# Four batches of 128-wide Hadamard products, from fp32 products to two passes on high and low parts

## The chip, the cores and the metric

The kernel runs on one core of a Trainium2 chip. Its engines work side by side, each through its own queue in order: PE (matmuls; PEld is its weight load), DVE (VectorE), ACT (ScalarE), POOL (GpSimd), and SP, which here issues DMAs. The metric is the device time of one execution in microseconds (us), the median of several runs; lower is better. One further execution was taken by the hardware profiler; all rows come from that one.

## The reference

One transformer layer with modulation, on x of (4, 512, 512): attention, then a feed-forward part whose inputs go through Walsh-Hadamard transforms (`fwht`). Cut to what matters here:

```python
h = _layernorm(x, axis=-1) * (1 + cb) + sb
x = x + gb * _L0_ffn_ref(h, ...)
# in _L0_ffn_ref:
x = fwht(x * SU_ug) / SCALE              # rows of 512
x_up = x @ W_up.T * (Wscale_ug[:INTER] * SCALE)
x_gate = x @ W_gate.T * (Wscale_ug[INTER:] * SCALE)
x = jax.nn.silu(x_gate) * x_up
x = fwht(x * SU_dp) / SCALE              # rows of 2048
x = x @ W_down.T * (Wscale_dp * SCALE)
```

## The kernel before

The program has two stages, `stage_attention` and `stage_tail`; the change is in the tail. The tail ends the attention output of batches 2 and 3, normalizes the four batches, transforms them, and then runs the feed-forward part in eight slices of the 2048 inner columns (`NE` = 8, e = 0 to 7), with eight `up_gate` steps (j = 0 to 7, two for each batch) and four `down` blocks, one for each batch, in each slice.

Large products are made in three passes on parts: an operand is split into a high part, its copy to the type fp32r, made by ACT, and a low part, the difference, also fp32r, made by DVE. hi x hi, lo x hi and hi x lo are accumulated in PSUM. The lines are 1417 (attention output), 1478 (`up_gate`) and 1500 (`down`). The Hadamard matrix of 128 (`had`, entries 1 and -1) is stored as fp32r; line 1185 uses it in two passes on the parts of the weights.

The transform of a batch of normalized rows (T = 512 columns, H = 512 in four blocks of 128) has these steps:
- ACT normalizes (`normalize`, line 1565), PE transposes (line 1431), ACT evicts into z with the modulation applied (`evacuate`, line 1576).
- The four blocks are combined by two levels of butterflies: sums on POOL (lines 1869 and 1874), differences on DVE (lines 1679 and 1684). The first level goes from z to z2, the second back to z. The semaphore `fly2` tells that z is done.
- PE multiplies each block with the 128-wide Hadamard matrix (`hadamard_128`, line 1444), as fp32: four products a batch, each with both operands read as fp32. A product shows as two MATMUL records in the trace.
- ACT evicts the high part h2_hi (`transform_hi`, line 1583), DVE the low part h2_lo (`transform_lo`, line 1697), which also frees the bank (`h_free`).

z and z2 of batches 0 and 2 have tiles of their own (z, and tile_b or tile_a); those of batches 1 and 3 lie in the arena.

All of this is woven into the order written out for each engine. For PE: outputs 8 to 11 with the transposes of batch 0, four weight steps, output 12, products of batch 0, output 13, transposes of batch 1, outputs 14 and 15; then, between the `up_gate` steps of the first slice, weight step 4 and the products of batch 1 after (0, 0), transposes of batch 2 after (0, 1), products of batch 2 after (0, 2), transposes of batch 3 after (0, 3), products of batch 3 after (0, 4), and then `down(0)`. `down(0)` waits until all h2_lo are done, as its banks are those of the products.

ACT and DVE have their own order. ACT: `silu` (line 1599) of (0, 0), `normalize(2)`, weight step 4 (line 1554), `transform_hi(1)`. DVE: the activation of (0, 0), the low part of weight step 4 (line 1690), `transform_lo(1)`, the row statistics of batch 3. Ahead of that, DVE goes through weight steps 0 to 3, output 12 (lines 1634 and 1642) and `transform_lo(0)`. For batch 3 DVE has the turn of a raw weight (line 1775) ahead of `transform_lo(3)`.

Of the kernel before, what the change touches and what calls it, by code (L numbers as in the profile page):

```python
# [20 lines left out]
F32 = mybir.dt.float32  # L21
# [5 lines left out]
P = 128  # L27
# [50 lines left out]
def build_program(nc, a, stop=4):  # L78
    ctx = ExitStack()

    def sem(name):
        return ctx.enter_context(nc.semaphore(name))

    def dram(name, shape):
        return nc.dram_tensor(name, shape, F32, kind="Internal").ap()

    with ctx:

        out_gate_d = dram("out_gate_d", (B, H))
        attn_d = dram("attn_d", (B, G, P, T))  # L90
        ga_d = dram("ga_d", (B, 2 * H))
        x1_d = dram("x1_d", (B, NT, P, H))
        wd_d = dram("wd_d", (KB, P, INTER))


        def keep(name, shape, dt=F32):
            return ctx.enter_context(nc.sbuf_tensor(name, shape, dt))

        ident = keep("ident", [P, P])
        had = keep("had", [P, P], F32R)  # L100
        cols = keep("cols", [P, R_N])
        modc = keep("modc", [P, 4, KB, B])
        ffn_scale = keep("ffn_scale", [P, 2, IB])
        neg_half = keep("neg_half", [P, NT])
        bank = [ctx.enter_context(nc.psum_tensor(f"bank{i}", [P, 512], F32)) for i in range(8)]


        pair_w = [keep(f"pair_w_{part}", [P, KB, H], F32R) for part in ("hi", "lo")]

        pair_x = [keep(f"pair_x_{part}", [P, KB, T], F32R) for part in ("hi", "lo")]  # L110
        mod_acc_at = nc.sbuf_base
        mod_acc = keep("mod_acc", [P, H])
        tile_a = keep("tile_a", [P, 4, H])
        tile_b = keep("tile_b", [P, 4, H])


        arena_at = nc.sbuf_base
        arena = keep("arena", [P, 4 * NT, H])
        pair_o = [nc.alloc_sbuf_tensor_at(f"pair_o_{part}", [P, KB, T], F32R, offset=arena_at + i * KB * T * 4)
                  for i, part in enumerate(("hi", "lo"))]  # L120
        gab = keep("gab", [P, 4, H])
        stage_attention(nc, a, sem, bank, dict(
            ident=ident, had=had, cols=cols, modc=modc, ffn_scale=ffn_scale, neg_half=neg_half,
            mod_acc=mod_acc, attn_d=attn_d, wd_d=wd_d, out_gate_d=out_gate_d, tile_a=tile_a, tile_b=tile_b,
            pair_w=pair_w, pair_x=pair_x, arena=arena, pair_o=pair_o, gab=gab, ga_d=ga_d, x1_d=x1_d))
        if stop >= 3:
            h2_hi = keep("h2_hi", [P, KB, B * T], F32R)
            h2_lo = keep("h2_lo", [P, KB, B * T], F32R)
            raw_ug = keep("raw_ug", [P, 2, EB, H])
            raw_dn = keep("raw_dn", [P, KB, EB * P])  # L130
            wd_t_hi = keep("wd_t_hi", [P, H], F32R)
            tensors = dict(
                ident=ident, had=had, cols=cols, modc=modc, neg_half=neg_half, attn_d=attn_d, mod_acc=mod_acc,
                out_gate_d=out_gate_d, x1_d=x1_d, wd_d=wd_d, ffn_scale=ffn_scale, h2_hi=h2_hi, h2_lo=h2_lo,
                tile_a=tile_a, tile_b=tile_b, pair_w=pair_w, pair_x=pair_x, raw_ug=raw_ug, raw_dn=raw_dn,
                arena=arena, pair_o=pair_o, gab=gab, ga_d=ga_d,
                mod_acc_at=mod_acc_at, wd_t_hi=wd_t_hi, slot0=slice_tiles(keep))
            stage_tail(nc, a, sem, bank, tensors)


# [1069 lines left out]
def stage_tail(nc, a, sem, bank, t):  # L1210

    ctx = ExitStack()
    with ctx:  # L1213
# [24 lines left out]
        z = (z_even, t["arena"][:, 0:NT, :]) * 2  # L1238
        z2 = (t["tile_b"][:], t["arena"][:, NT:2 * NT, :], t["tile_a"][:], t["arena"][:, NT:2 * NT, :])


        ACC_AT = (2, 3, 1, 0)

# [20 lines left out]
        def y_place(i):  # L1264
# [3 lines left out]
            if n < 0:  # L1268
# [2 lines left out]

        names = ("x3_loaded gab_loaded x_ready o_psum o_free o_added "
                 "stats_done aggr_done vareps_done rstd_done shift_done normed tr_psum tr_free "
                 "x1_stored1 x1_stored2 x1_stored3 fly1 fly2 h_psum hi_done h_free "
                 "modc_psum modc_chain ug0_loaded dn0_loaded prep0_psum prep0_hi prep0_lo "
                 "ug_loaded dn_loaded turned prep_psum prep_hi prep_lo g_psum u_psum silu_done "
                 "act_done act_hi_done act_split y_psum acc_done og_loaded0 og_loaded1 x1_loaded0 x1_loaded1 "
# [127 lines left out]
        def _(pe):  # L1405
# [27 lines left out]
                    ins.then_inc(s["tr_psum"], 1)  # L1433

            def hadamard_128(b):
                pe.wait_ge(s["fly2"], 2 * b + 2)
                if b == 0:
                    pe.wait_ge(s["prep0_lo"], 2 * EB)
                for kb in range(KB):
                    if b == 1 and kb < 2:  # L1440
                        pe.wait_ge(s["h_free"], 2 + kb + 1)
                    elif b > 1:
                        pe.wait_ge(s["h_free"], (b - 1) * KB + kb + 1)
                    nc.tensor.matmul(h_bank[b][kb][:], t["had"][:].bitcast(F32), z[b][:, kb, :], start=True,  # L1444
                                     stop=True).then_inc(s["h_psum"], 1)

            def weights(steps):
# [102 lines left out]
        def _(act):  # L1550
# [17 lines left out]
            def evacuate(b):  # L1568
# [4 lines left out]
                for kb in range(KB):  # L1573
# [3 lines left out]
                                         bias=t["modc"][:, 2, kb, b:b + 1],  # L1577
                                         scale=t["modc"][:, 3, kb, b:b + 1]).then_inc(s["tr_free"], 1)

            def transform_hi(b):  # L1580
                for kb in range(KB):
                    act.wait_ge(s["h_psum"], b * KB + kb + 1)
                    nc.scalar.activation(t["h2_hi"][:, kb, b * T:(b + 1) * T], h_bank[b][kb][:],
# [41 lines left out]
        def _(dve):  # L1625
# [60 lines left out]
            def weights(steps):  # L1686
                for j in steps:
# [2 lines left out]
                    nc.vector.tensor_tensor(lo, weight_source(j, prep0_bank[j]), hi.bitcast(F32),  # L1690
                                            ALU.subtract).then_inc(s["prep0_lo"], 1)

            def transform_lo(b):
                for kb in range(KB):
                    dve.wait_ge(s["hi_done"], b * KB + kb + 1)
                    cs = slice(b * T, (b + 1) * T)
# [219 lines left out]
```

## Time and profile before

| | |
|---|---|
| time, median of 3 runs | 1013.54 us (1013.46 to 1013.55) |
| profiled execution | 1016.41 us, of it 1014.7 us span from the first to the last instruction |
| PE busy | 964.6 us (95% of the span) |
| DVE, ACT, POOL busy | 681.6, 431.0, 336.9 us |
| mean granted TensorE clock | 0.991 |
| stretch with the four batches' transforms | about 405 to 545 us |

Times in a timeline row are the start from the span's begin and the duration, both in us; in brackets stands the idle time of the engine before it and what ended that. A busy PE isn't PE at its peak, as its matmuls are pipelined: the end of a matmul's record lies some 0.16 us behind the start of the next one's slot. The granted clock is a share of 2.4 GHz.

### The profile page before, as it was taken

The page shows a single profiled execution, that of the slowest core. Times are in us where ns is not written, and L with a number is a line of the kernel's source. Part 1 is how long each engine was busy: PE and PEld are TensorE (multiplying, and loading weights), DVE is VectorE, ACT ScalarE, POOL GpSimd, SP SyncE. Part 2 cuts the span into 40 slices and gives each one's busy share as a digit, 9 for nine tenths or more (in the row PEclk, how much of TensorE's full clock was granted, in tenths as well). Part 3 has the DMA queues.
Part 4 walks back from the last instruction along what each step waited for, and adds up shares of the span by engine and source line. Part 5 has one row for each costly group of instructions (what it writes and reads, how often), then busy time and mean ns, then how long its engine had stood idle before and what let it go on. Part 6 is the DMA issues. An engine that isn't in the chain of part 4 may idle for free.

```text
span 1014.7 us, 15019 instructions
## 1 busy us (share of the span) xinstructions
PE 964.6 (95%) x5337; PEld 722.5 (71%) x5337; DVE 681.6 (67%) x1117; ACT 431.0 (42%) x1028; POOL 336.9 (33%) x445
## 2 busy tenths in 40 slices
PE   5899999999999999888899999999999999999998
PEld 2666666656666666666588888888888888888886
DVE  5778787898787887878564545555545454554787
ACT  3488888888888886336411111111110111111100
POOL 1579588587697766663200000000000000000000
PEclk9999999999999999999999999999999999999999
DMA  7302400511203501531230210212102103000242
GB/s 286 125 1 95 136 12 18 193 43 58 90 12 95 191 29 63 198 83 34 60 61 2 42 21 1 43 21 35 29 1 41 21 1 54 10 1 1 84 138 91
DMA packets 110539, 63.84 MB, mean 63 GB/s; under 512 B 89257, under 2 KB 92141, under 8 KB 108929
## 3 DMA queue, kind: packets, MB, share of 16 engines
q1 hardware_dynamic: 108176, 59.18, 20.9%
q10 hardware_dynamic: 2160, 3.67, 1.0%
q8 instruction: 43, 0.70, 0.3%
q14 instruction: 32, 0.25, 0.1%
q0 software_dynamic: 128, 0.03, 0.0%
HBM read 47.11 MB, written 15.75 MB: 62 GB/s over the span
## 4 chain that ended last, share of the span: by engine, by line
PE 52%; DVE 4%; issue 1%; ACT 1%; POOL 1%; POOLq 0%; DVEq 0%; ACTq 0%
PE bank L1478 32%; PE bank L1500 16%; PE bank L1444 1%; PE bank L1417 1%; DVE stats L1648 1%; PE bank L1185 1%; DVE gab L1754 1%; PE bank L1431 0%; POOL arena L1869 0%; POOLq L1213 0%; POOL z L1874 0%; DVE shift L1659 0%; DVE h_lo L1697 0%; ACT arena L1576 0%; ACT tile_b L1565 0%
## 5 line engine op out<-in xcount | busy, mean ns | idle before, releaser
L1599 ACT ACTIVATE act_f<-bank,ffn_scale 128x512 f32<-128x512 f32 x64 | 44.1, 689 | 390.7 <-PE bank L1478 390.7
L950 DVE TENSOR_REDUCE neg_max<-bank 128x1 f32<-128x512 f32 x256 | 158.7, 681 | 53.0 <-PE bank L514 53.0
L696 ACT ACTIVATE probs<-bank,neg_max 128x512 f32<-128x512 f32 x256 | 174.7, 698 | 13.6 <-DVE neg_max L950 12.9
L1711 DVE SCALAR_TENSOR_TENSOR act_f<-bank,ffn_scale,act_f 128x512 f32<-128x512 f32 x64 | 48.0, 751 | 171.5 <-PE bank L1478 170.9
L677 ACT ACTIVATE probs_t<-bank 128x128 f32<-128x128 f32 (+3 forms) x256 | 106.3, 445 | 46.7 <-PE bank L538 46.4
L538 PEld LDWEIGHTS bank<-ident,probs 128*128 128x128 f32 x640 | 74.5, 141 | 69.7 <-issue 54.7
L538 PE MATMUL bank<-ident,probs 128*128 128x128 f32 x640 | 106.3, 281 | 4.1 <-ACT ht_f L647 2.4
L1108 POOL TENSOR_SCALAR_AFFINE_SELECT probs_t<-probs_t 128x128 f32<-128x128 f32 x256 | 83.0, 334 | 80.8 <-ACT probs_t L677 79.4
L1500 PE MATMUL bank<-wdn_hi,pair_x_hi 128*128 128x512 f32 x256 | 99.9, 390 | 1.5 <-DVE h_lo L1697 1.5
L1478 PE MATMUL bank<-h_hi,wug_hi 128*128 128x512 f32 x256 | 100.6, 393 | 0.0
L1500 PE MATMUL bank<-wdn_lo,pair_x_hi 128*128 128x512 f32 x256 | 99.6, 389 | 0.0
L1478 PE MATMUL bank<-h_hi,wug_lo 128*128 128x512 f32 x256 | 99.6, 389 | 0.0
L1478 PE MATMUL bank<-h_lo,wug_hi 128*128 128x512 f32 x256 | 99.6, 389 | 0.0
L1478 PE MATMUL bank<-h_hi,pair_w_hi 128*128 128x512 f32 x256 | 99.6, 389 | 0.0
L1478 PE MATMUL bank<-h_lo,pair_w_hi 128*128 128x512 f32 x256 | 99.6, 389 | 0.0
L1478 PE MATMUL bank<-h_hi,pair_w_lo 128*128 128x512 f32 x256 | 99.6, 389 | 0.0
L1500 PE MATMUL bank<-wdn_hi,pair_x_lo 128*128 128x512 f32 x256 | 99.6, 389 | 0.0
L1123 POOL TENSOR_TENSOR wdn<-wdn 128x512 f32<-128x512 f32 x64 | 89.9, 1414 | 0.9
L1732 DVE TENSOR_TENSOR arena<-bank,arena 128x512 f32<-128x512 f32 x96 | 66.2, 689 | 34.8 <-PE bank L1500 32.1
L514 PE MATMUL bank<-qk_rot 32*128 32x512 f32 x512 | 73.9, 647 | 12.9 <-ACT probs L696 10.8
L1500 PEld LDWEIGHTS bank<-wdn_hi,pair_x_hi 128*128 128x128 f32 x256 | 48.0, 188 | 13.0 <-issue 2.3
L1478 PEld LDWEIGHTS bank<-h_hi,wug_hi 128*128 128x128 f32 x256 | 48.1, 188 | 10.4 <-issue 0.5
(235 smaller groups left out, 1791.5 us busy)
## 6 DMA issues: line engine op xcount, KB each, us to landing
tile_a<-in_L_attn_x SPq DMA_DIRECT2D x4, 1024.0 KB, 6.7
wdn<-in_L_ffn_W_down SPq DMA_DIRECT2D x4, 1024.0 KB, 4.7
tile_b<-in_L_wmod SPq DMA_DIRECT2D x4, 1024.0 KB, 5.8
wd_d<-wdn SPq DMA_DIRECT2D x4, 1024.0 KB, 9.1
raw_ug<-in_L_ffn_W_up SPq DMA_DIRECT2D x28, 128.0 KB, 2.9
raw_ug<-in_L_ffn_W_gate SPq DMA_DIRECT2D x28, 128.0 KB, 3.2
raw_dn<-wd_d SPq DMA_DIRECT2D x56, 64.0 KB, 2.2
attn_d<-attn_out SPq DMA_DIRECT2D x12, 256.0 KB, 2.0
```

Source lines behind the costliest of these rows:

```text
L514: ins = nc.tensor.matmul(s_bank[h][:], qk_rot[hs, m % 2, 0, q * P:(q + 1) * P], qk_rot[hs, m % 2, 1, :], start=True, stop=True)
L538: ins = nc.tensor.transpose(out[:, j * P:(j + 1) * P], probs[:, uu % HG, j * P:(j + 1) * P], t["ident"][:])
L677: nc.scalar.activation(probs_t[q // 2][:, h, 0:q + 1, q % 2 * P:(q % 2 + 1) * P], turn_bank[TURN["probs", uu] % 2][:, 0:(q + 1) * P].rearr ...
L696: nc.scalar.activation(probs[:, u % HG, :], s_bank[u % HG][:], ACT.Exp, bias=neg_max[:, m % 2, u:u + 1], accum_out=row_sum[:, m % 2, u:u + ...
L950: nc.vector.tensor_reduce(neg_max[:, m % 2, u:u + 1], s_bank[h][:], AX.X, ALU.max, negate=True).then_inc(s["neg_max_done"], 1)
L1108: nc.gpsimd.affine_select(out=v, in_=v, compare_op=ALU.is_ge, fill=0.0, base=0, pattern=[[1, P]], channel_multiplier=-1).then_inc(s["maske ...
L1123: nc.gpsimd.tensor_tensor(w[:, ms, op, ns], v[:, ms, 0, ns], v[:, ms, 1, ns], (ALU.add, ALU.subtract)[op]).then_inc(s["butterfly"], 1)
L1478: ins = nc.tensor.matmul(bk[ib % 2][:], w[:, which, kb, ib * P:(ib + 1) * P], h[:, kb, b * T:(b + 1) * T], start=kb == 0 and n == 0, stop= ...
L1500: ins = nc.tensor.matmul(out[:], x[:, half, ib, ts], w[:, ib, :], start=ib == 0 and n == 0, stop=ib == EB - 1 and n == 2)
L1599: nc.scalar.activation(act_f[:, ib % 2, :], g_bank[ib % 2][:], ACT.Silu, scale=fs[:, 1, e * EB + ib:e * EB + ib + 1]).then_inc(s["silu_don ...
L1711: nc.vector.scalar_tensor_tensor(out=f, in0=u_bank[ib % 2][:], scalar=fs[:, 0, e * EB + ib:e * EB + ib + 1], in1=f, op0=ALU.mult, op1=ALU. ...
L1732: nc.vector.tensor_tensor(acc(b, tt), y[:], acc(b, tt), ALU.add).then_inc(s["acc_done"], 1)
```

## The change

The products of line 1444 are no longer fp32 products. Once the butterfly of a batch is done, ACT copies each block of z into an fp32r tile (`z_hi`, `split_z_hi`), DVE subtracts that from z (`z_lo`, `split_z_lo`), and PE makes two passes, had x z_hi and had x z_lo, accumulated in one bank. `z_hi` lies where z2 was, `z_lo` overwrites z. The splits are called at the head of `transform_hi` and `transform_lo`, so they take the place in ACT's and DVE's queues just ahead of the evictions of the same batch's products. PE waits for the low part of each block (`z_lo_done`) in place of `fly2`.

```diff
--- before.py
+++ after.py
@@ -110,7 +110,9 @@
         pair_x = [keep(f"pair_x_{part}", [P, KB, T], F32R) for part in ("hi", "lo")]
         mod_acc_at = nc.sbuf_base
         mod_acc = keep("mod_acc", [P, H])
+        tile_a_at = nc.sbuf_base
         tile_a = keep("tile_a", [P, 4, H])
+        tile_b_at = nc.sbuf_base
         tile_b = keep("tile_b", [P, 4, H])
 
 
@@ -134,7 +136,8 @@
                 out_gate_d=out_gate_d, x1_d=x1_d, wd_d=wd_d, ffn_scale=ffn_scale, h2_hi=h2_hi, h2_lo=h2_lo,
                 tile_a=tile_a, tile_b=tile_b, pair_w=pair_w, pair_x=pair_x, raw_ug=raw_ug, raw_dn=raw_dn,
                 arena=arena, pair_o=pair_o, gab=gab, ga_d=ga_d,
-                mod_acc_at=mod_acc_at, wd_t_hi=wd_t_hi, slot0=slice_tiles(keep))
+                mod_acc_at=mod_acc_at, wd_t_hi=wd_t_hi, slot0=slice_tiles(keep), tile_a_at=tile_a_at, tile_b_at=tile_b_at,
+                arena_at=arena_at)
             stage_tail(nc, a, sem, bank, tensors)
 
 
@@ -1238,6 +1241,13 @@
         z = (z_even, t["arena"][:, 0:NT, :]) * 2
         z2 = (t["tile_b"][:], t["arena"][:, NT:2 * NT, :], t["tile_a"][:], t["arena"][:, NT:2 * NT, :])
 
+        def parts_at(name, at):
+            return nc.alloc_sbuf_tensor_at(name, [P, KB, T], F32R, offset=at)
+
+        arena_parts = [parts_at(f"z_part{i}", t["arena_at"] + i * KB * T * 4) for i in range(2)]
+        z_lo = (parts_at("z_lo_even", z_at), arena_parts[0]) * 2
+        z_hi = (parts_at("z_hi0", t["tile_b_at"]), arena_parts[1], parts_at("z_hi2", t["tile_a_at"]), arena_parts[1])
+
 
         ACC_AT = (2, 3, 1, 0)
 
@@ -1271,7 +1281,7 @@
 
         names = ("x3_loaded gab_loaded x_ready o_psum o_free o_added "
                  "stats_done aggr_done vareps_done rstd_done shift_done normed tr_psum tr_free "
-                 "x1_stored1 x1_stored2 x1_stored3 fly1 fly2 h_psum hi_done h_free "
+                 "x1_stored1 x1_stored2 x1_stored3 fly1 fly2 z_hi_done z_lo_done h_psum hi_done h_free "
                  "modc_psum modc_chain ug0_loaded dn0_loaded prep0_psum prep0_hi prep0_lo "
                  "ug_loaded dn_loaded turned prep_psum prep_hi prep_lo g_psum u_psum silu_done "
                  "act_done act_hi_done act_split y_psum acc_done og_loaded0 og_loaded1 x1_loaded0 x1_loaded1 "
@@ -1433,7 +1443,6 @@
                     ins.then_inc(s["tr_psum"], 1)
 
             def hadamard_128(b):
-                pe.wait_ge(s["fly2"], 2 * b + 2)
                 if b == 0:
                     pe.wait_ge(s["prep0_lo"], 2 * EB)
                 for kb in range(KB):
@@ -1441,7 +1450,9 @@
                         pe.wait_ge(s["h_free"], 2 + kb + 1)
                     elif b > 1:
                         pe.wait_ge(s["h_free"], (b - 1) * KB + kb + 1)
-                    nc.tensor.matmul(h_bank[b][kb][:], t["had"][:].bitcast(F32), z[b][:, kb, :], start=True,
+                    pe.wait_ge(s["z_lo_done"], b * KB + kb + 1)
+                    nc.tensor.matmul(h_bank[b][kb][:], t["had"][:], z_hi[b][:, kb, :], start=True, stop=False)
+                    nc.tensor.matmul(h_bank[b][kb][:], t["had"][:], z_lo[b][:, kb, :], start=False,
                                      stop=True).then_inc(s["h_psum"], 1)
 
             def weights(steps):
@@ -1577,7 +1588,13 @@
                                          bias=t["modc"][:, 2, kb, b:b + 1],
                                          scale=t["modc"][:, 3, kb, b:b + 1]).then_inc(s["tr_free"], 1)
 
+            def split_z_hi(b):
+                for kb in range(KB):
+                    act.wait_ge(s["fly2"], 2 * b + 2)
+                    nc.scalar.activation(z_hi[b][:, kb, :], z[b][:, kb, :], ACT.Copy).then_inc(s["z_hi_done"], 1)
+
             def transform_hi(b):
+                split_z_hi(b)
                 for kb in range(KB):
                     act.wait_ge(s["h_psum"], b * KB + kb + 1)
                     nc.scalar.activation(t["h2_hi"][:, kb, b * T:(b + 1) * T], h_bank[b][kb][:],
@@ -1690,7 +1707,14 @@
                     nc.vector.tensor_tensor(lo, weight_source(j, prep0_bank[j]), hi.bitcast(F32),
                                             ALU.subtract).then_inc(s["prep0_lo"], 1)
 
+            def split_z_lo(b):
+                for kb in range(KB):
+                    dve.wait_ge(s["z_hi_done"], b * KB + kb + 1)
+                    nc.vector.tensor_tensor(z_lo[b][:, kb, :], z[b][:, kb, :], z_hi[b][:, kb, :].bitcast(F32),
+                                            ALU.subtract).then_inc(s["z_lo_done"], 1)
+
             def transform_lo(b):
+                split_z_lo(b)
                 for kb in range(KB):
                     dve.wait_ge(s["hi_done"], b * KB + kb + 1)
                     cs = slice(b * T, (b + 1) * T)
```

## Rows read from the trace of the kernel before

**Rows 1.** The page: busy time (share, instructions), and the chain that ended last by line.

```profile
PE 964.6 (95%) x5337; PEld 722.5 (71%) x5337; DVE 681.6 (67%) x1117; ACT 431.0 (42%) x1028; POOL 336.9 (33%) x445
...
PE bank L1478 32%; PE bank L1500 16%; PE bank L1444 1%; PE bank L1417 1%; DVE stats L1648 1%; PE bank L1185 1%; DVE gab L1754 1%; PE bank L1431 0%; POOL arena L1869 0%; POOLq L1213 0%; POOL z L1874 0%; DVE shift L1659 0%; DVE h_lo L1697 0%; ACT arena L1576 0%; ACT tile_b L1565 0%
```

**Rows 2.** Windows by stage: length, busy time of each engine (instructions), granted clock, DMA.

```profile
405.00:545.00 140.00, 124.66 (x580) 92.87 (x579) 97.79 (x150) 49.93 (x78) 46.94 (x25) 0.98 0.31 79
545.00:1014.00 469.00, 464.97 (x2051) 384.34 (x2049) 263.49 (x415) 64.10 (x104) 0.00 (x0) 1.00 0.16 34
```

**Rows 3.** Chain that ended last, in order of time: start, us, what.

```profile
437.67 5.10 PE bank L1444 x8
...
480.63 5.40 PE bank L1444 x8
...
513.44 5.44 PE bank L1478 x24
```

**Rows 4.** Timeline of PE around the four groups of products.

```profile
437.67 1.19 PE L1444 MATMUL bank<-z,had 128*128 128x512 f32 x1 [3.50 <-DVE wug_lo L1690]
...
459.97 0.63 PE L1182 MATMUL bank<-ident,raw_dn 128*128 128x128 f32 x4 [0.87 <-ACT act_f L1599]
460.44 3.60 PE L1444 MATMUL bank<-arena,had 128*128 128x512 f32 x8
...
479.65 0.63 PE L1182 MATMUL bank<-ident,raw_dn 128*128 128x128 f32 x4 [1.52 <-ACT act_f L1599]
...
502.51 3.70 PE L1444 MATMUL bank<-arena,had 128*128 128x512 f32 x8 [2.38 <-POOL arena L1874]
507.71 0.47 PE L1500 MATMUL bank<-wdn_hi,pair_x_hi 128*128 128x512 f32 x1 [1.50 <-DVE h_lo L1697]
```

**Rows 5.** Windows of PE alone: length, PE busy, granted clock, DMA.

```profile
437.60:440.40 2.80, 2.73 (x4) 0.50 0.10 39
440.40:443.00 2.60, 2.60 (x8) 0.97 0.16 58
...
481.20:484.60 3.40, 3.40 (x6) 0.55 0.70 110
...
502.50:507.70 5.20, 3.70 (x8) 1.00 0.00 0
```

**Rows 6.** Timeline of ACT, 405 to 545 us.

```profile
406.98 1.66 ACT L746 ACTIVATE pair_o_hi<-wdn 128x512 fp32r<-128x512 f32 x3
...
464.89 0.57 ACT L1554 ACTIVATE wd_t_hi<-bank 128x512 fp32r<-128x512 f32 x1
...
470.49 2.98 ACT L1576 ACTIVATE z<-bank,modc 128x512 f32<-128x512 f32 x4
...
492.51 2.98 ACT L1576 ACTIVATE arena<-bank,modc 128x512 f32<-128x512 f32 x4
...
505.39 0.60 ACT L1583 ACTIVATE h_hi<-bank 128x512 fp32r<-128x512 f32 x1 [0.26 <-PE bank L1444]
506.25 0.60 ACT L1583 ACTIVATE h_hi<-bank 128x512 fp32r<-128x512 f32 x1 [0.26 <-PE bank L1444]
```

**Rows 7.** Timeline of DVE, 405 to 545 us.

```profile
438.16 1.10 DVE L1642 TENSOR_TENSOR arena<-arena,act_f 128x512 f32<-128x512 f32 x1
...
457.03 0.69 DVE L1642 TENSOR_TENSOR arena<-arena,act_f 128x512 f32<-128x512 f32 x1
...
465.49 0.69 DVE L1690 TENSOR_TENSOR wd_t_lo<-bank,wd_t_hi 128x512 fp32r<-128x512 f32 x1 [1.61 <-ACT wd_t_hi L1554]
466.10 2.47 DVE L1697 TENSOR_TENSOR h_lo<-bank,h_hi 128x512 fp32r<-128x512 f32 x4
...
502.93 0.70 DVE L1775 STREAM_TRANSPOSE tile_b<-raw_ug 128x512 f32<-128x512 f32 x1
```

**Rows 8.** Timeline of POOL, 405 to 545 us.

```profile
434.01 6.37 POOL L1857 TENSOR_TENSOR arena<-arena,gab 128x512 f32<-128x512 f32 x4
...
477.18 3.40 POOL L1874 TENSOR_TENSOR z<-tile_a 128x1024 f32<-128x1024 f32 x1 [1.24 <-DVE tile_a L1679]
```

## The prediction

> **What bounds the kernel now.** I read the page first: PE is busy for 95% of the span, and the chain that ended last is mostly PE's two big loops, lines 1478 and 1500 [rows 1]. The windows by stage then show that this holds from 545 us to the end, where PE works 464.97 of 469 us, but not in the stretch that the change edits: from 405 to 545 us PE works 124.66 of 140 us [rows 2]. After that stretch PE has no slack, so what PE loses or gains in it goes into the total one for one. The question is therefore when PE leaves each of the four groups of Hadamard products (line 1444, one group per batch), and the views for that are the chain in order of time and the timelines of PE, ACT, DVE and POOL around them.
>
> Four moments count, here called b0 to b3:
> - b0: PE starts at 437.67 after 3.50 us without work, held by the DVE's weight splits (`prep0_lo`), and the products end 5.10 us later, at 442.77 [rows 3, 4].
> - b1: PE comes to it with its data long ready: turned weights at 459.97, products from 460.44 for 3.60 us, to 464.04 [rows 4].
> - b2: PE waits until POOL has ended the butterfly (477.18 + 3.40 = 480.58), starts at 480.63 and ends at 486.03 [rows 3, 4, 8].
> - b3: PE waits 2.38 us for POOL, works 502.51 to 506.21, and `down(0)` waits for the last `h_lo` until 507.71 [rows 4].
>
> **The price of a product.** One fp32 product frees its bank 0.86 us after the one before (505.39 to 506.25 in ACT's evictions) [rows 6]. A pass on fp32r operands takes 5.44 us / 24 = 0.227 us [rows 3], so two take 0.455 us. On PE alone the change removes 16 x (0.86 - 0.455) = 6.5 us at full clock, and adds nothing else there. All 16 products lie on PE's path.
>
> **The price of the split.** Each batch gets four ACT copies and four DVE subtractions, 128x512. ACT's nearest row is the same copy from SBUF to an fp32r half, 1.66 / 3 = 0.55 us each [rows 6]. DVE's nearest row is the split of the products' result, 2.47 / 4 = 0.62 us each, though with one source in PSUM [rows 7]; with both in SBUF the gated add takes 0.69 us alone and 1.10 us where POOL runs beside it [rows 7, 8]. I take 0.61 to 0.62 from start to start and 0.69 for one alone, since at b1 to b3 POOL has nothing queued beside them. From butterfly ready to the first pass that is 0.6 (ACT) + 0.15 (semaphore) + 0.65 (DVE) + 0.15 = 1.55 us, and the fourth low part comes 3 x 0.61 = 1.8 us later, so that the last pass pair ends at 1.55 + 1.8 + 0.6 = 4.0 us (a pass ends in the records some 0.16 us after its slot). A group of fp32 products takes 3.6 us. Where PE waits for the butterfly there is thus nothing to win at full clock. Where it didn't wait, it wins only if the splits are done ahead, and that is a matter of the order in the queues.
>
> **Where the splits stand in the queues.** The new waits go in front of the whole `transform_hi` and `transform_lo`, so behind the splits on ACT the four evictions of the same batch are queued, and on DVE the four `h_lo` and all that follows; PE's matmul waits for each low part, and behind it all of PE's work.
>
> b0. ACT is free early. DVE first does the weight splits and the two steps of output 12, the second of which runs 438.16 to 439.26 beside POOL's bias adds, 434.01 to 440.38 [rows 7, 8]. So the first low part comes at about 440.3, not at 437.67: PE stands 6.2 us instead of 3.5. Passes at full clock would end at 442.8, as now; at half clock (below) at 443.8. I take +1.0, bounds 0.0 and +2.0 (four subtractions at 1.10 us).
>
> b1. This is the large one. ACT comes to the splits only after `normalize(2)` and the eviction of weight step 4, which ends at 464.89 + 0.57 = 465.46 [rows 6]; DVE comes to them after the low part of that step, 465.49 + 0.69 = 466.18 [rows 7]. Both stand behind work of batch 2 that ends 5 us after PE arrives. First low part at 466.8, fourth at 468.65. PE stands from 460.4 to 466.9; today the same lateness costs nothing, as only the evictions of the products wait, and `up_gate(0, 1)` doesn't need them. The last pass would end at 469.4 at full clock, against 464.04 now: +5.3. At half clock it ends at about 470.3: +6.3, which I take; upper bound +7.1 (all pairs and the first matmuls behind them at half clock).
>
> Does a later wait swallow this? PE's next waits are 1.52 us for `act_f` at 479.65 and the end of POOL's butterfly [rows 4, 8]. The butterfly of batch 2 starts from ACT's evictions of PE's own transposes, 470.49 + 2.98 = 473.47 [rows 6], so it moves with PE. It takes 7.1 us from there now; without the DVE backlog, as at b3, 6.95 [rows 4, 6]. So b2's input moves by about 6.15 of the 6.3, and the 1.52 us wait only turns into a wait for z.
>
> b2. PE's products run at half clock today. The new path from z ready is 4.0 us at full clock, 4.9 at half, against 486.03 - 480.58 = 5.45 now. So -0.5, and -0.15 from the line above: I take -0.6, bounds -1.6 and +0.3.
>
> b3. DVE is still at a weight turn until 502.93 + 0.70 = 503.63 [rows 7], so the first low part comes at 504.2 and PE starts at 504.3, 4.4 us after its last work. `down(0)` waits for the whole chain, last pass, `h_hi`, `h_lo`. At full clock the last pass ends at 506.8, `h_hi` at 507.6, `h_lo` at 508.4: `down(0)` at 508.5, +0.8. At half clock +1.5, which I take; up to +3.0 if `down(0)` itself begins at half clock.
>
> **The clock.** Today the granted clock is 0.50 from 437.60 to 440.40, after the wait of 3.50 us, and 0.97 after that; it is 0.55 from 481.20 to 484.60, after the gaps around 479.65; after the 2.38 us gap before b3 it stays at 1.00 [rows 4, 5]. At 1.2 GHz (0.50) a pair takes 0.91 us, more than the 0.61 us between low parts, so PE paces the group. The new gaps, 6.2, 6.5, about 3.8 and 4.4 us, are all longer than that at b0 today, so I put the four groups at half clock for about 2.8 us of work each, as in the row from 437.60. The Trainium skill (TensorE: Matmul & The Clock Gate, HAM oscillation — how this bites in real kernels) says that waits between bursts of matmuls throttle the array again and that the next burst starts cold; it speaks against a change that trades array work for waits. By that rule the sum is the one below, without it the one at full clock. The trace agrees at b0, and no row of before shows it for b1 or b3.
>
> A second rule concerns b0 alone. The Trainium skill (GPSIMD Engine Reference, Key points) says that POOL shares its SBUF interfaces with VectorE and that instructions with two SBUF inputs contend. By it b0 would lie towards its +2.0, and the row at 1.10 us agrees.
>
> **The sum.** +1.0 + 6.3 - 0.6 + 1.5 = +8.2 us. Against the profiled execution's own 1014.7 us of span and 1016.41 us in all that is 1022.9 and 1024.6; that execution lies 2.87 us above the median of the runs, so I forecast 1013.54 + 8.2 = 1021.7 us. The lower bounds give 0.0 + 5.3 - 1.6 + 0.8 = +4.5 (1018.0), the upper ones 2.0 + 7.1 + 0.3 + 3.0 = +12.4 (1025.9). The two added semaphores, the moved allocations and the smaller in-place tiles cost nothing that I can find: `z_lo` overwrites z, `z_hi` the first butterfly's output, both dead by then.
>
> **Rivals.**
> - The products are the bound and the splits ride in idle time. ACT works 49.93 of the 140 us here, and PE is the busiest engine [rows 2]. If ACT and DVE had the parts ready before PE arrives, the time would be 1013.54 - 6.5 = 1007.0. It decides at b1: the first low part would have to be there by 460.44, and in this order it can't be before 466.8. Chance 5%.
> - The stall at b1 is absorbed. For it: the chain in this stretch runs through DVE, ACT and POOL as well as PE, and PE waits 1.52 us at 479.65 and until 480.63 [rows 3, 4]. If b2's butterfly moved by the DVE's 2.5 us of added work and not by PE's 6.3, the sum falls by 3.8 us: 1017.9. Against it: the butterfly starts from PE's own transposes. Chance 8%, of which 2% end within 0.2%.
> - The clock holds at full through the new gaps: the sum at full clock, 0.0 + 5.3 - 1.6 + 0.8 = +4.5, 1018.0. For it: b3 today. By the rule of the Trainium skill named above (TensorE: Matmul & The Clock Gate, HAM oscillation — how this bites in real kernels) it would not. Chance 8%.
> - More half-clock time and slower subtractions: the upper bounds, 1025.9 or more. Chance 7%.
> - The change doesn't do what it says, the products still going as fp32 or the passes at another rate: PE saves nothing and the last pass pair of each group takes longer; +12 or more, in the range's upper end. The same `had` tile in fp32r already feeds line 1185, so 1%.
>
> **How the numbers follow.** The forecast has 71%. The range, 1017.5 to 1026, takes in its bounds, the absorbed stall, the full clock and most of the upper case. A measurement of this kernel can tell about 0.2% (2 us) from no change. Faster 5% (the first rival), within 0.2% 2%, slower 93%.
>
> **What would show it.** Right: PE idle before the products of b1 for about 6.5 us, ended by DVE's subtraction for `z_lo`; ACT's four copies of batch 1 directly after the eviction of weight step 4; granted clock near 0.5 at b1; the span from the end of b3 on as now. Wrong: splits of batch 1 that run before 462 us; a wait at b1 under 3 us; a granted clock of 1.00 at b1 and b3; or a stretch after 545 us that differs in length by over 1 us.

## The result and the profile after

The changed kernel takes 1027.74 us (median; 1025.16 to 1028.10), the kernel before 1013.54 us: 14.2 us more. The ratio is 1.0129, 95% interval 1.0108 to 1.0151. The forecast was 1021.7 us with a range up to 1026.0: the direction was right, the size too small, and the time lies outside the range.

The page and the windows by stage of the changed kernel answer to [rows 1, 2]:

```profile
PE 960.2 (94%) x5337; PEld 725.1 (71%) x5337; DVE 691.2 (68%) x1133; ACT 439.7 (43%) x1044; POOL 337.2 (33%) x445
```

```profile
405.00:545.00 140.00, 110.69 (x483) 87.72 (x482) 101.92 (x158) 55.18 (x87) 44.19 (x22) 0.89 0.31 79
545.00:1023.00 478.00, 473.96 (x2090) 391.95 (x2088) 268.75 (x423) 65.64 (x106) 0.00 (x0) 1.00 0.16 34
```

PE is busy for 4.4 us less in the whole span, and the span (1023.4 us) is longer. The loss lies in the stretch with the transforms: there PE works 110.69 us of 140 instead of 124.66, and the mean granted clock is 0.89 instead of 0.98. Behind it PE is as busy as before.

PE's timeline, the rows that answer to [rows 4]: start, duration, and in brackets the wait ahead and what ended it.

```profile
437.10 0.76 PE L1454 MATMUL bank<-z_hi,had 128*128 128x512 f32 x1 [6.91 <-DVE z_lo_even L1713]
...
464.83 0.77 PE L1454 MATMUL bank<-z_part,had 128*128 128x512 f32 x1 [6.33 <-DVE z_part L1713]
...
487.02 0.77 PE L1454 MATMUL bank<-z_hi,had 128*128 128x512 f32 x1 [4.26 <-DVE z_lo_even L1713]
...
509.51 0.77 PE L1454 MATMUL bank<-z_part,had 128*128 128x512 f32 x1 [4.18 <-DVE z_part L1713]
...
514.76 0.77 PE L1511 MATMUL bank<-wdn_hi,pair_x_hi 128*128 128x512 f32 x1 [1.50 <-DVE h_lo L1721]
```

Four waits of 6.91, 6.33, 4.26 and 4.18 us, all for the low parts, stand where before had 3.50, none, 0.35 and 2.38. ACT and DVE show the places in the queues (timelines of ACT, then of DVE), which answer to [rows 6, 7]:

```profile
462.79 0.57 ACT L1565 ACTIVATE wd_t_hi<-bank 128x512 fp32r<-128x512 f32 x1
463.26 2.18 ACT L1594 ACTIVATE z_part<-arena 128x512 fp32r<-128x512 f32 x4
```

```profile
435.21 3.55 DVE L1713 TENSOR_TENSOR z_lo_even<-z,z_hi 128x512 fp32r<-128x512 f32 x4
...
464.00 2.49 DVE L1713 TENSOR_TENSOR z_part<-arena,z_part 128x512 fp32r<-128x512 f32 x4
...
483.74 1.20 DVE L1741 CAST pair_x_hi<-act_f 128x512 fp32r<-128x512 f32 x1
...
486.19 2.49 DVE L1713 TENSOR_TENSOR z_lo_even<-z,z_hi 128x512 fp32r<-128x512 f32 x4
```

ACT's copies of batch 1 follow the eviction of weight step 4 without a gap, and DVE's subtractions follow at 464.00: PE had been standing since 458.5. The four subtractions take 2.49 us alone and 3.55 us at batch 0, where POOL's adds run beside them.

Windows of PE in the four groups and behind them (length, PE busy, granted clock, DMA), the answer to [rows 5]:

```profile
437.00:440.00 3.00, 2.90 (x7) 0.50 0.00 0
440.00:441.00 1.00, 1.00 (x5) 0.82 0.00 0
...
464.80:467.60 2.80, 2.77 (x7) 0.50 0.00 0
...
486.90:490.50 3.60, 3.48 (x8) 0.50 0.29 45
490.50:491.50 1.00, 1.00 (x4) 0.50 0.00 0
...
509.50:513.20 3.70, 3.69 (x8) 0.50 0.00 0
513.20:514.70 1.50, 0.06 (x1) 0.50 0.00 0
514.70:518.50 3.80, 3.74 (x9) 0.50 0.00 0
518.50:519.50 1.00, 1.00 (x5) 0.81 0.00 0
```

All four groups begin at 1.2 GHz (0.50), and those of batches 2 and 3 stay there to their end. At batch 3 the clock doesn't come back for 9 us: not in the passes, not in the wait that follows, and not in the first 3.8 us of `down(0)`. The chain of waits has that block as one row:

```profile
514.76 7.65 PE bank L1511 x24
```

The same 24 passes take 5.72 us in the chain of before.

To compare profiles, time is counted from one fixed point, the second half of batch 0's transposes (PE's row of line 1431, 1441 in the changed kernel, that waits for ACT's z; 425.60 before, 421.62 after), as the attention stage ahead of it differs by up to 4 us between executions. The stretch is cut at the same rows of batches 1, 2 and 3, at the first matmul of `down(0)` and at the end. In us, against the first profile of before (589.10 from the point to the end):

| part of the forecast | taken | after, first profile | second | third | with unread passes (`warm`) |
|---|---|---|---|---|---|
| b0 (to batch 1's transposes) | +1.0 | +1.89 | +2.10 | +2.12 | +0.85 |
| b1 (to batch 2's) | +6.3 | +6.30 | +6.37 | +6.42 | +5.35 |
| b2 (to batch 3's) | -0.6 | +0.96 | +1.00 | +1.03 | -0.67 |
| b3 (to `down(0)`) | +1.5 | +1.88 | +1.88 | +1.89 | +0.80 |
| `down(0)` to the end | 0 | +1.65 | +1.67 | +1.62 | -0.34 |
| sum | +8.2 | +12.68 | +13.02 | +13.08 | +5.99 |

The profiles of before differ among themselves, too: by 1.6 us in the sum and by up to 1.7 us in a single part (last experiment), so a part is known less well than these decimals say.

### The profile page after: what moved, and what is told of

It reads as the page before. It is cut to its first block, busy times and chain, and to the rows that moved or that the text cites. A ratio compares the mean times of both kernels' runs of the same rounds, so it can differ in the third digit from the quotient of the medians.

```text
span 1023.4 us, 15058 instructions
## 1 busy us (share of the span) xinstructions
PE 960.2 (94%) x5337; PEld 725.1 (71%) x5337; DVE 691.2 (68%) x1133; ACT 439.7 (43%) x1044; POOL 337.2 (33%) x445
## 4 chain that ended last, share of the span: by engine, by line
PE 52%; DVE 4%; ACT 1%; issue 1%; POOL 1%; DVEq 0%; ACTq 0%
PE bank L1489 32%; PE bank L1511 16%; PE bank L1427 1%; PE bank L1454 1%; PE bank L1188 1%; PE bank L1455 1%; DVE gab L1778 1%; DVE stats L1665 0%; PE bank L1441 0%; POOL tile_a L1893 0%; POOL arena L1893 0%; DVE act_f L1651 0%; ACT arena L1587 0%; ACT z L1587 0%; ACT tile_b L1576 0%
## 5 line engine op out<-in xcount | busy, mean ns | idle before, releaser
L1511 PEld LDWEIGHTS bank<-wdn_hi,pair_x_hi 128*128 128x128 f32 x256 | 48.6, 190 | 13.1 <-issue 2.2
L1511 PEld LDWEIGHTS bank<-wdn_lo,pair_x_hi 128*128 128x128 f32 x256 | 48.5, 189 | 10.2
```

The lines of the kernel that those rows point to most:

```text
L1511: ins = nc.tensor.matmul(out[:], x[:, half, ib, ts], w[:, ib, :], start=ib == 0 and n == 0, stop=ib == EB - 1 and n == 2)
```

## The experiments

Two theories stood against each other behind the result. Place and clock: the new waits are set by where the splits stand in ACT's and DVE's queues, and PE works at half clock behind each of them. Work: the added instructions cost what they cost, wherever they stand, and the clock is a symptom. All ratios below are against the kernel before on the same chip.

**Batch 1 alone, and all but batch 1.** A list picks the batches that are split; the others keep the fp32 products (shown for batch 1 alone; the other kernel has (0, 2, 3)).

```diff
+SPLIT = (1,)
...
             def hadamard_128(b):
+                if b not in SPLIT:
+                    pe.wait_ge(s["fly2"], 2 * b + 2)
...
+                    if b not in SPLIT:
+                        nc.tensor.matmul(h_bank[b][kb][:], t["had"][:].bitcast(F32), z[b][:, kb, :], start=True,
+                                         stop=True).then_inc(s["h_psum"], 1)
+                        continue
```

> The split and the two passes for batch 1 alone; batches 0, 2 and 3 keep their fp32 products. Theory (the splits of batch 1 stand behind normalize(2) and weight step 4, PE stands some 6.3 us and then works at half clock): +6.3 us, as in the tail of the changed kernel between the ends of the products of batches 0 and 1, so about 1019.8 us; batch 1 alone is the largest of the four. Rival (each batch costs its added ACT and DVE work, wherever it stands): a quarter of 14.2 us, +3.6, 1017.1 us.

> The split and the two passes for batches 0, 2 and 3; batch 1 keeps its fp32 products. Theory: 14.2 less 6.3, +7.9 us, 1021.4 us, of it about +4.2 at batch 3 up to the end of down(0) and about +1.9 at batch 0. Rival (equal shares): +10.7 us, 1024.2 us.

Batch 1 alone: 1022.68 us (1019.67 to 1023.76), ratio 1.0082 (1.0060 to 1.0104), 9.3 us more than the 1013.39 us of before. All but batch 1: 1022.56 us, ratio 1.0083 (1.0065 to 1.0100), 9.2 us more. Neither number was met (1019.8 and 1021.4 by the theory, 1017.1 and 1024.2 by the rival), and the two add up to 18.5 us, not to 14.2: the parts don't add. The profiles tell a good part of why. Batch 1 alone has +7.4 us up to batch 2's transposes, most of it the wait of 6.33 us with its half clock, as expected, but this time the half clock ran on into the first matmuls behind the passes (+7.15 at batch 1, not +6.3); up to batch 3's nothing more; then 1.5 us at batch 3, whose fp32 products nobody had touched. PE's timeline there, and its windows:

```profile
508.44 5.20 PE L1457 MATMUL bank<-arena,had 128*128 128x512 f32 x8 [2.37 <-POOL arena L1907]
```

```profile
507.50:508.40 0.90, 0.00 (x0) 0.82 0.00 0
508.40:513.40 5.00, 4.96 (x8) 0.69 0.00 0
```

The same wait for POOL, 2.37 against 2.38 us in [rows 4], but this time the clock fell: 5.20 us instead of 3.70. So a part of any difference here is where the clock falls, and that changes from run to run. The equal-shares rival falls with the profile: batch 1 costs over 6 us up to batch 2's transposes, and without it that cost is gone from there (all but batch 1: +2.73 at batch 1's transposes and still +2.73 at batch 2's). From batch 0's transposes to the end the kernel without batch 1 has +7.5 us, near the theory's +7.9; its start of the tail, ahead of them, took 13.05 us instead of 11.15.

**PE kept at work in the waits.** Passes that nobody reads, into banks that the next matmul overwrites, ahead of each group (27, 24, 16, 15) and of `down(0)` (5):

```diff
+            def warm(out, rhs, count):
+                for _ in range(count):
+                    nc.tensor.matmul(out[:], t["had"][:], rhs, start=True, stop=True)
+
             def hadamard_128(b):
                 if b == 0:
+                    pe.wait_ge(s["o_free"], 4)
+                    warm(o_bank[1], wo_hi[:, 0, :], 27)
                     pe.wait_ge(s["prep0_lo"], 2 * EB)
+                else:
+                    pe.wait_ge(s["h_free"], 3 if b == 1 else (b - 1) * KB + 1)
+                    warm(h_bank[b][0], slots[0][0][:, 0, 0:2, :], (24, 16, 15)[b - 1])
...
+                    pe.wait_ge(s["act_done"], 6)
+                    warm(g_bank[1], slots[0][0][:, 0, 0:2, :], 5)
                     pe.wait_ge(s["h_free"], B * KB)
```

> The changed kernel with passes that nobody reads (had x a weight tile, into a bank that the next matmul overwrites) while PE would stand ahead of the products of each batch and ahead of down(0). If half clock behind the waits costs what the traces suggest (8 passes at 0.43 instead of the pace of the low parts, and 1.9 us in down(0)), the tail gets 1.2 + 1.0 + 1.45 + 1.25 + 1.9 = 6.8 us shorter: about 1020.9 us, granted clock 1.00 in all four groups. If the waits alone set the end and the clock is only a symptom, nothing changes: 1027.7 us.

1021.79 us, ratio 1.0079 (1.0064 to 1.0094): 5.95 us less than the changed kernel, with 87 passes more. PE's windows in the groups of batches 0 to 3 and in `down(0)`:

```profile
440.60:443.60 3.00, 2.99 (x12) 1.00 0.00 0
467.10:470.00 2.90, 2.81 (x11) 1.00 0.00 0
488.40:491.30 2.90, 2.84 (x11) 1.00 0.31 51
509.30:512.40 3.10, 3.06 (x12) 1.00 0.00 0
513.40:519.00 5.60, 5.55 (x24) 1.00 0.01 3
```

The clock is 1.00 throughout. The low parts still decide when each group starts (the passes fill all but 0.65 to 0.90 us of each wait), and the stretch is 12.68 - 5.99 = 6.7 us shorter, as expected (6.8). Half clock is a cost of its own here, not a symptom.

**The same at batch 3 alone.** The edit is that of `warm`, without the passes ahead of batches 0, 1 and 2.

> The changed kernel with the unread passes ahead of the products of batch 3 and of down(0) alone. Theory: batch 3 and the first matmuls of down(0) cost 1.9 + 1.65 us in the changed kernel and 0.5 to 0.9 with the clock at full there: about 2.8 us less than the changed kernel in the same call. Rival (the cost at batch 3 is the longer chain of ACT and DVE work): no more than 0.5 us less.

1026.27 us, ratio 1.0119 (1.0103 to 1.0135), 2.2 us less than the 1028.49 us of the changed kernel on the same chip (`after_again`, below). In the profile batch 3 costs +0.79 and the rest -0.35, against +1.88 and +1.65: 3.1 us less. So of the 3.5 us at batch 3 only 0.8, less 0.35, is the longer chain of ACT and DVE. The whole stretch is only 2.0 us shorter than in `after_again`, as batches 0 and 1, which this kernel doesn't touch, cost 0.9 us more here; with four runs of each kernel, whose ranges overlap, the time alone would not settle it.

**Batch 1's splits moved.**

```diff
             def transform_hi(b):
-                split_z_hi(b)
+                if b != 1:
+                    split_z_hi(b)
...
             evacuate(1)
+            split_z_hi(1)
             for e, j, _ in order():
...
             def transform_lo(b):
-                split_z_lo(b)
+                if b != 1:
+                    split_z_lo(b)
...
             evict_output(15)
+            split_z_lo(1)
             row_statistics(2)
```

> The changed kernel with only the place of batch 1's splits moved: ACT's copies ahead of the first silu, DVE's subtractions behind output 15 and ahead of the row statistics of batch 2. Theory (place in the queues, not the work): PE's wait ahead of batch 1's products falls from 6.3 us to under 1.5; the row statistics of batch 2 come 2.5 us later, and so about 2.4 us come back at batch 2. Net 3.5 to 5 us less than the changed kernel: 1022.7 to 1024.2 us. Rival (the added work itself): 1027.7 us as before the move.

1023.99 us, ratio 1.0097 (1.0082 to 1.0112): 3.75 us less than the changed kernel, with the same instructions. PE's timeline at batch 1:

```profile
462.98 0.63 PE L1185 MATMUL bank<-ident,raw_dn 128*128 128x128 f32 x4 [1.70 <-ACT act_f L1618]
463.37 0.47 PE L1454 MATMUL bank<-z_part,had 128*128 128x512 f32 x1
...
465.29 0.39 PE L1489 MATMUL bank<-h_hi,wug_hi 128*128 128x512 f32 x1
```

No wait for the low parts is left, and the eight passes take 1.92 us from the first to the next step. What comes back comes later: the statistics of batch 2 stand behind the moved subtractions, `normalize(2)` starts only at 466.67, the second silu stands behind that in ACT's queue and ends at 472.59, and PE waits 1.85 us for it ahead of line 1188. In common time `normalize(2)` starts 3.2 us later than in the changed kernel, as the 2.49 us of subtractions now stand in front of it.

Not all of the gain is the place's, though. From batch 1's transposes to batch 3's this profile has +4.1 us against before, the changed kernel +7.3 to +7.5: about 3.3 us less, and these are the moved splits'. Batch 0 has 0.6 to 0.8 us more. The other 2 us come from `down(0)`, -0.31 instead of +1.65: the waits at batch 3 were the same (4.20 and 1.50 us), but here the clock was back before `down(0)` began (its first row, 0.77 in the changed kernel):

```profile
515.72 0.47 PE L1511 MATMUL bank<-wdn_hi,pair_x_hi 128*128 128x512 f32 x1 [1.50 <-DVE h_lo L1724]
```

**Both cures together.** The edits of `early_b1` and of `warm` in one kernel, with unread passes ahead of weight step 6 as well and none at batch 1.

> The changed kernel with both cures: unread passes in the waits ahead of batches 0, 2 and 3 and of down(0), and batch 1's splits moved ahead of the first silu and of the row statistics of batch 2. Theory (12.7 us of the profile are 6.7 us of half clock and 6.0 us of waits, of which 5.35 stand at batch 1, and about half of those come back as a later butterfly of batch 2): about +2 to +3 us against before in the stretch from batch 0's transposes, 1016 us. Rival (the moved splits give nothing once the clock is at full): as with the unread passes alone, +6.0 us, 1020 us.

1018.03 us, ratio 1.0039 (1.0028 to 1.0050). From the transposes the profile has 592.21 us, +3.1, which is near the theory and far from +6.0; the time itself is +4.0, above the 1016 expected. One wait was not covered, and the clock fell behind it (timeline of PE, then a window):

```profile
468.89 0.63 PE L1188 MATMUL bank<-wd_t_hi,had 128*128 128x512 f32 x1 [1.84 <-ACT act_f L1632]
```

```profile
470.00:474.00 4.00, 3.92 (x21) 0.69 0.00 0
```

Even with both cures the two passes don't reach the fp32 products.

**The passes without the splits.** The last butterfly level writes fp32r at once (DVE's differences as POOL's sums, which are shown), the calls of the splits are left out, and PE passes over that twice.

```diff
-                    pe.wait_ge(s["z_lo_done"], b * KB + kb + 1)
-                    nc.tensor.matmul(h_bank[b][kb][:], t["had"][:], z_hi[b][:, kb, :], start=True, stop=False)
-                    nc.tensor.matmul(h_bank[b][kb][:], t["had"][:], z_lo[b][:, kb, :], start=False,
-                                     stop=True).then_inc(s["h_psum"], 1)
+                    if kb == 0:
+                        pe.wait_ge(s["fly2"], 2 * b + 2)
+                    for n in range(2):
+                        ins = nc.tensor.matmul(h_bank[b][kb][:], t["had"][:], z_lo[b][:, kb, :], start=n == 0, stop=n == 1)
+                    ins.then_inc(s["h_psum"], 1)
...
-                nc.gpsimd.tensor_tensor(zb[:, 0:2, :], wb[:, 0:2, :], wb[:, 2:4, :], ALU.add).then_inc(s["fly2"], 1)
+                nc.gpsimd.tensor_tensor(z_lo[b][:, 0:2, :], wb[:, 0:2, :], wb[:, 2:4, :], ALU.add).then_inc(s["fly2"], 1)
```

> Two passes and no split: the last butterfly level writes fp32r straight away, PE makes both passes on that, as soon as the butterfly is done. The low parts are left out and the first pass is made twice, so the values are others; what is timed is PE's gain from the passes without the cost of the splits. Theory: at batch 0 and 2 about -1.3 us each (8 passes at half clock against fp32 products at half clock), at batch 3 -1.1 through the last h_lo, at batch 1 the 1.6 us come back as a wait, as DVE's queue sets the butterfly of batch 2: about -4, 1009.5 us. Rival (PE is the bound everywhere): -6.5, 1006.9 us. If the passes didn't pay at all: 1013.4 us.

1010.45 us, ratio 0.9974 (0.9962 to 0.9986): 3.5 us less, and 5.0 us less in the profile's stretch. The passes do save PE time; the saving at batch 1 came back as a wait at batch 2, as expected. Who waited for whom (us in total, times, longest):

```profile
PE bank L1185 <- ACT act_f L1616: 3.9, 2, 3.0
```

The longest was 1.52 us in [rows 4], at 479.65. At batch 0 the profile gained 3.1 us and not the 1.3 expected, and there the passes are not the whole cause: behind a wait like the one of before (3.42 against 3.50 us) the clock stayed at 1.00 and the eight passes took 2.11 us.

```profile
435.46 2.11 PE L1456 MATMUL bank<-z_lo_even,had 128*128 128x512 f32 x8 [3.42 <-DVE wug_lo L1707]
```

At half clock they would have taken some 1.6 us more (8 x 0.2 us). So the gain on offer is 3.5 us in the time at most, and the splits, their waits and the half clock behind them cost about 1028 - 1010 = 18 us.

**Unread passes in the kernel before.** Here the kernel before, without the change, gets them ahead of the products of batches 0 (14), 2 (6 ahead of weight step 6, and 1) and 3 (9), and of `down(0)` (5), with the same `warm` as above.

> The kernel before, without the change, with passes that nobody reads while PE stands ahead of the products of batch 0 (14), ahead of weight step 6 (6) and the products of batch 2 (1), ahead of those of batch 3 (9) and ahead of down(0) (5). Theory (half clock costs the kernel before, too: its products of batch 0 take 4.94 us and those of batch 2 5.23 us from start to the next slot, at full clock 3.44): 1.5 + 1.8 = 3.3 us less, 1010.1 us, granted clock 1.00 in all groups. Rival (the clock there is no cost on the path): no change, 1013.4 us.

1012.28 us against 1013.94 us of before, ratio 0.9981 (0.9973 to 0.9990): faster than both kernels, by 1.7 us and not 3.3. In the profile the stretch from the transposes is 585.92 us, 3.2 us less than the first profile of before, and the windows of the two groups show what was bought:

```profile
432.90:440.00 7.10, 6.76 (x23) 1.00 0.10 37
478.00:484.50 6.50, 6.50 (x23) 1.00 0.74 132
```

Why the time gains only half of that is not settled; the scatter of the part ahead of the transposes is of that size.

**Second and third profiles of the two kernels**, with no edit.

> The kernel before once more, for a second profile. The first profile has 414.45 us up to the first matmul of the tail and 11.15 us from there to the second half of batch 0's transposes; kernels with the same attention stage show 410.5 to 413.1 and 11.15 to 13.1. If both vary from run to run, this profile shows others, and the stretch from those transposes to the end stays at 589.1 us within 0.5. If half clock can fall on the products of batch 3 here too, as in the kernel with batch 1 alone, that stretch is 1.4 us longer.

> The same kernel before, a third profile, with the same two expectations: 589.1 us from batch 0's transposes to the end if the clock falls at the same places each time, 1 us or more beside it if not.

> The changed kernel once more, for a second profile. From the transposes of batch 0 to the end the first profile is 12.7 us longer than that of before. If that is the change's own cost, this profile shows the same within 0.5 us, and the rest up to the 14.2 us of the medians lies ahead of that (the attention stage or the start of the tail). If the clock's fall and return differ from run to run, the four groups differ by 1 us or more.

> The changed kernel, a third profile. Three profiles of before have 11.15 us each from the tail's first matmul to the second half of batch 0's transposes, two of the changed kernel 11.15 and 11.75, eight of its variants 11.15 to 13.1. If half clock falls on this start more often in the changed kernel, it is again over 11.15 us here, and part of what the medians show beyond the 12.4 us behind the transposes is found. From the transposes to the end: 602 us within 0.5.

Before: 590.57 and 588.98 us from the transposes to the end (589.10 in the first). The second profile again shows the clock falling behind the 2.37 us wait at batch 3, with nothing changed (timeline of PE, then its window):

```profile
499.39 5.18 PE L1444 MATMUL bank<-arena,had 128*128 128x512 f32 x8 [2.37 <-POOL arena L1874]
```

```profile
499.30:504.50 5.20, 5.11 (x8) 0.70 0.00 0
```

The third profile has the sum of the first, but not because the clock fell at the same places: the products of batch 0 took 1.6 us longer than in the first (6.71 against 5.10), those of batch 2, at full clock, 1.7 us less (3.70 against 5.40), behind the same waits, and the two cancel.

```profile
434.70 6.71 PE L1444 MATMUL bank<-z,had 128*128 128x512 f32 x8 [3.51 <-DVE wug_lo L1690]
...
479.26 3.70 PE L1444 MATMUL bank<-z,had 128*128 128x512 f32 x8 [0.35 <-POOL z L1874]
```

After: 602.12 and 602.18 us (601.78 in the first), median 1028.49 us, ratio 1.0140 (1.0125 to 1.0155). The three agree within 0.4 us in the sum and within 0.25 us in each part of the table: behind these waits the clock fell each time.

The mean of the three profiles is 602.0 - 589.6 = 12.5 us. The medians differ by 14.2 and 14.6 us. The part ahead of the transposes is 425.6, 422.4 and 422.6 us before, and 421.6, 424.9 and 424.0 us after, the same on average, but it varies by 4 us. Some of that is the clock once more: from the tail's first matmul to the transposes all three profiles of before have 11.15 us; the changed kernel has 11.15, 11.75 and 11.72, and its variants up to 13.1, with a window such as this one of `warm_b3` behind the start of the tail (length, busy time of PE, PEld, DVE, ACT, POOL, clock, DMA):

```profile
412.60:419.00 6.40, 6.32 (x22) 5.14 (x23) 3.88 (x14) 0.00 (x0) 5.65 (x5) 0.52 0.84 276
```

Why that start is at half clock more often in the variants was not tried, and the last 2 us by which the medians exceed these means stay open.

## Why the prediction was wrong in size

- **Direction, place and batch 1: right.** ACT's copies of batch 1 stand directly behind weight step 4, DVE's behind the low part of that step, PE waits 6.33 us for them (taken: 6.5) and the part costs +6.30 (taken: +6.3), of it 5.35 with the clock at full (taken: 5.3). Moving the same instructions took 3.75 us off the time, most of it at batch 1.
- **No later wait swallows it: right.** The table's b2 is not negative, and POOL's butterfly of batch 2 ended 484.66 + 3.98 - 480.58 = 8.06 us later in common time, while PE stood 8.19 us later by then.
- **The clock: the step that failed.** "I put the four groups at half clock for about 2.8 us of work each, as in the row from 437.60." That it would fall at all four was right; the length at batches 2 and 3 was not. In the sum the clock had 8.2 - 4.5 = 3.7 us, 1.0 each at batches 0 to 2 and 0.7 at batch 3; with PE kept at work the stretch is 6.7 us shorter. By part (first profile less `warm`): 1.04, 0.95, 1.63, 1.08, and 1.99 behind the first matmul of `down(0)`. The last is the largest miss: "+1.5, which I take; up to +3.0 if `down(0)` itself begins at half clock" priced batch 3 at 1.5, and it measured 1.88 + 1.65 = 3.5 us, above its upper bound. The passes at half clock, the wait of 1.5 us and 3.8 us of `down(0)` all lay in one slow stretch of 9 us. With it fails one sign of being right, "the span from the end of b3 on as now"; the other three hold. How long the slow stretch lasts varies: with the splits moved, the same two waits left `down(0)` at full clock.
- **The rest of the miss.** The time lies 14.2 - 8.2 = 6.0 us above the forecast: 3.0 are the clock's (6.7 against 3.7), 1.5 the waits at full clock (5.99 against 4.5, the next two points), and 1.5 lie outside the stretch of the first profile and stay open.
- **b0 at full clock: 0.0 taken, +0.85 measured** (`warm`). The subtractions were put at 0.61 us from start to start and took 3.55 / 4 = 0.89 beside POOL. The 1.10 us row was at hand and entered only the upper bound. The Trainium skill (GPSIMD Engine Reference, Key points) says that POOL shares SBUF interfaces with VectorE and contends with instructions of two SBUF inputs; the trace agrees, 0.89 against 0.62.
- **b2 at full clock: -1.6 taken, -0.67 measured.** DVE didn't stand ready: turn, activation and the low part of weight step 6 ended only as the subtractions began at 486.19, 1.53 us after POOL (484.66), where 0.75 had been counted; the copy of line 1741 took 1.20 us beside POOL's adds, its counterpart in before 0.54. The timeline of before could have told: there, too, DVE was in the same work until 482.18, 1.60 us after POOL's end (480.58).

```profile
481.50 0.68 DVE L1690 TENSOR_TENSOR wd_t_lo<-bank,wd_t_hi 128x512 fp32r<-128x512 f32 x1
```

- **Two smaller points.** "PE's products run at half clock today" holds at batch 2 for two of the three profiles of before, so the gain booked there was never sure. The gap at batch 3, put at 4.4 us, is 4.2 by its own rows (504.3 less 502.51 - 2.38) and was 4.18; no term hangs on it.
- **The rival that came nearest** was "more half-clock time and slower subtractions", at 7% and 1025.9 us or more; both halves of it held. The range left out too much of it. For the clock at full through the new gaps no profile of the changed kernel speaks; the rule of the Trainium skill (TensorE: Matmul & The Clock Gate, HAM oscillation — how this bites in real kernels), that a burst behind a wait starts cold, agrees with the trace at all four groups.
- **The saving on PE** was put at 6.5 us; without the splits 3.5 us reach the time, at most. Against that stand two more steps on two engines in front of every product.

## What to carry to other kernels

When a product is made cheaper by preparing its operand on other engines, look first at where that preparation stands in their queues and at what PE does meanwhile: here at most 3.5 us of saving stood against waits of 4 to 7 us at four places. Price every new wait of PE twice, as the wait and as the half clock behind it, and let the upper bound of the second run on through the next short wait into the matmuls behind it. Don't read a difference of 1 to 2 us from one profile of each kernel, as the clock falls at other places from one execution to the next. A wait that can't be avoided can be filled with passes that nobody reads; that alone made the kernel before 0.19% faster.

## What was not expected of the hardware

- The same wait of 2.37 us ahead of batch 3's fp32 products left the granted clock at 1.00 in two profiles of the kernel before and brought it to a mean of 0.70 in the third: 3.70 against 5.18 us for the same products.
- In the changed kernel the clock stayed at 0.50 from 509.5 to 518.5 us although PE worked 3.69 us, stood 1.5 us and worked 3.74 us in that time.
- With batch 1's splits moved the same two waits (4.20 and 1.50 us) had the clock back at full for `down(0)`; the products of batch 2 in before ran at half clock in two profiles and at full in the third, behind the same waits.
- 87 passes more made the changed kernel 5.95 us faster.
